# A graph network on one core: dense transfers of 125 partitions cut at partition 120 instead of 112

**Profile.** How to read it: one execution, slowest core, us unless ns; L and a number is a source line. 1 busy time by engine, 2 the same in 40 slices (tenths; PEclk the granted TensorE clock), 3 DMA queues, 4 the chain that set the end, 5 groups by cost and what they waited for, 6 DMA issues and landing times. The chain is left out here.

```text
span 5836.0 us, 57393 instructions
## 1 busy us (share of the span) xinstructions
PE 3144.8 (54%) x14308; PEld 2230.4 (38%) x14308; DVE 2661.5 (46%) x5653; ACT 1572.9 (27%) x3101; POOL 3969.9 (68%) x3511
## 2 busy tenths in 40 slices
PE   3334333333358889897444444438444444366767
PEld 2222222222236776676333333327333333262222
DVE  4333433433346676674444344311222222208998
ACT  0111111111035565564333233211222222202222
POOL 5888888888754454452788888852888888605664
PEclk9555555555578898897555555558555555587878
DMA  6111111111133333332111111126111111176665
GB/s 207 17 17 17 17 17 17 17 17 17 15 89 132 107 121 127 112 115 85 26 18 18 18 18 18 18 44 150 19 19 19 19 19 19 15 177 184 189 174 154
DMA packets 448032, 379.61 MB, mean 65 GB/s; under 512 B 391019, under 2 KB 391519, under 8 KB 426003
## 3 DMA queue, kind: packets, MB, share of 16 engines
q1 hardware_dynamic: 55390, 310.44, 17.5%
q0 software_dynamic: 390400, 67.21, 11.5%
q10 hardware_dynamic: 2088, 0.17, 0.0%
HBM read 218.54 MB, written 156.03 MB: 64 GB/s over the span
## 5 line engine op out<-in xcount | busy, mean ns | idle before, releaser
L1189 PE MATMUL bank<-ident,e_key 125*125 125x125 f32 x1600 | 443.3, 438 | 1294.1 <-DVE same L834 757.7
L438 POOL DMA_INDIRECT agg_tab<-v_buf,s_idx x400 | 805.1, 2013 | 213.5 <-issue 129.3
L438 POOL DMA_INDIRECT y_tab<-v_buf,s_idx x400 | 804.5, 2011 | 156.0 <-issue 108.5
L1189 PEld LDWEIGHTS bank<-ident,e_key 125*125 125x125 f32 x1600 | 368.5, 325 | 1341.4 <-DVE same L834 775.9
L432 POOL DMA_INDIRECT e_buf<-agg_tab,g_idx x400 | 489.9, 1225 | 223.3 <-issue 219.7
L432 POOL DMA_INDIRECT e_buf<-in_x,g_idx x400 | 508.6, 1272 | 171.7 <-issue 121.3
L432 POOL DMA_INDIRECT e_buf<-x_tab,g_idx x400 | 505.7, 1264 | 134.9 <-issue 111.5
L1274 PE MATMUL bank<-w_blk,area 128*125 128x128 f32 x3200 | 505.9, 306 | 0.0
L988 ACT ACTIVATE g_idx<-end_i 125x8 int32 (+1 forms) x150 | 30.9, 208 | 1653.6 <-DMA e_buf<-agg_tab,g_idx 631.0
L1274 PEld LDWEIGHTS bank<-w_blk,area 128*125 128x125 f32 x3200 | 423.8, 206 | 102.0 <-issue 102.0
L485 POOL TENSOR_SCALAR m_stat<-m_stat 125x32 f32<-125x32 f32 (+3 forms) x408 | 93.9, 230 | 525.2 <-DVE m_stat L756 463.2
(11 more groups left out here) (171 smaller groups left out, 7401.7 us busy)
## 6 DMA issues: line engine op xcount, KB each, us to landing
agg_tab<-zeros SPq DMA_DIRECT2D x52, 992.0 KB, 11.6
blk<-agg_tab SPq DMA_DIRECT2D x100, 448.0 KB
area<-agg_tab SPq DMA_DIRECT2D x50, 896.0 KB
y_tab<-zeros SPq DMA_DIRECT2D x26, 992.0 KB, 20.8
area<-y_tab SPq DMA_DIRECT2D x25, 896.0 KB
x_tab<-area SPq DMA_DIRECT2D x25, 896.0 KB
area<-x_tab SPq DMA_DIRECT2D x25, 896.0 KB
out<-blk SPq DMA_DIRECT2D x25, 896.0 KB
```

Source lines behind the costliest of these rows:

```text
L438: g.indirect_dma_start(out=tab[:, :], out_offset=bass.IndirectOffsetOnAxis(ap=s_idx[:, b, e, k:k + 1], axis=0), in_=vals[:, b, k, e, :], i ...
L1189: return t_.matmul(bank[0:P, at_c:at_c + P], e_key[:, b, e, k:k + 1].to_broadcast([P, P]), idp, start=True, stop=True)
```

**Old kernel.**

| | before |
|---|---|
| time, median of 3 runs | 5834.68 us (5827.94 to 5846.25) |
| profiled execution: its span | 5836.0 us |
| busy: TensorE, weight loads | 3144.8 us (54%), 2230.4 us (38%) |
| busy: VectorE, ScalarE, GpSimd | 2661.5 us (46%), 1572.9 us (27%), 3969.9 us (68%) |
| DMA, mean over the span | 65 GB/s, 379.61 MB |
| hardware queue q1 | 55390 packets, 310.44 MB, 17.5% of 16 engines |
| software queue q0 (gathers, scatters) | 390400 packets, 67.21 MB, 11.5% |

**Task.**

```python
edge_index = jnp.stack([src, dst])
h = jnp.maximum(_layernorm(x, axis=-1), 0.0)
x = x + _L0_gnn_ref(h, edge_weight, edge_index, ...)
#   mi, mo = segment sums of ew * h[start], ew * h[end];  h = concat([mi, mo, h])
#   four times: h = tanh(layer_norm(h @ W + b, g, be))
h = jnp.maximum(_layernorm(x, axis=-1), 0.0)
x = x + _L1_gnn_ref(h, edge_index, edge_attr_2, ...)
#   _cgconv twice, over the same edges:
#     z = concat([x[dst], x[src], edge_attr])
#     m = sigmoid(z @ Wf + bf) * softplus(z @ Ws + bs)
#     agg = segment_sum(m, dst);  agg = batch_norm(agg) over all nodes
#     x = relu(agg + x)
return x
```

**Modification.** The one constant that sets where `halves` cuts a transfer goes from 112 to 120. Each pair of DMAs then has 120 and 5 partitions instead of 112 and 13; for 8 KB a partition, that is 960 KB and 40 KB instead of 896 KB and 104 KB. Number, order and waits of the transfers stay as they were.

```diff
@@ -49,7 +49,7 @@
 BLK = 32
 HB = BLK * D // 2
 NB = NCOL // BLK
-KA, KB = 112, P - 112
+KA, KB = 120, P - 120
 MAGIC = float(0x5F3759DF)
```

**Outcome.** Run time went up by 1.3%.

With the cut at 120 the kernel takes 5919.77 us (median of 4 runs, 5902.77 to 5920.76); the kernel before, with one more run, takes 5835.92 us. The ratio is 1.0127, with a 95% interval of 1.0098 to 1.0155: slower by 74 us at the ratio, by 84 us between the medians. The profiled execution after, 5901.0 us, is the shortest of the four runs, so the traces explain a difference of 65 us (5901.0 - 5836.0); where the other runs lose some 17 us more can't be read from it.

A forecast was written before the change was run, and what follows sets the result against it. The prediction took TensorE to bind `d_block` and VectorE to be busy for 321 of 340 us in the last stage. It summed 5835 + 4 (`d_block`) + 16 (last stage) + 2 (first load, last store) = 5857 us, range 5832 to 5884.

The forecast's parts named there:

- The direction: Whole kernel: slower by over 0.3% with a chance of 0.54, within 0.3% 0.40, faster by over 0.3% 0.06.
- In the MLP the DMA share is low, and I add nothing: MLP stage: its low DMA share was taken to mean no added time from the new cut.
- The mechanism forecast: Dense transfers: both begin at the same engine, so the fullest carries 9 rows, not 8; up to one eighth longer.
- the 1.3 us forecast: Last stage: the load that releases GpSimd's L610 after 10.5 us takes one eighth longer, 1.3 us.
- 16 us were forecast: Last stage: the load's delay reaches VectorE once in a pair of blocks, 12 x 1.3 = 16 us.
- 4 us forecast: `d_block`, reads of the aggregate table between the layers: 4 us more for both layers together.
- a DMA share of 0.74 x 9/8 = 0.83 stays under 1: `d_block`: even one eighth longer, transfers leave the DMA share below 1, and TensorE binds.
- 800 weight loads of 192 ns: `d_block`: these loads per layer make about 154 us, the stage's length, so TensorE binds.
- The way to the other side: Whole kernel: rows dealt on between transfers, or delay hidden in VectorE's hold-ups; stays at 5835 us; within 0.3% had 0.40.
- The other way: Last stage: later landing takes GpSimd's L610 off the time VectorE would be held up; kernel stays at 5835 us.

**Why the prediction was wrong.**

**The direction held; the size did not.** It forecast 5857 us, slower, within 5832 to 5884. Measured were 5919.77 us, where the kernel before took 5835.92.

**The main cause.** A dense transfer of 125 rows (one row is one partition's 8 KB) lands later, for two reasons at once. The 120 rows go over 15 engines with 8 rows each where 112 went over 16 with 7, and with the small transfer the fullest engine has 9 rows instead of 8; 15 packets at once were the commonest number in the last stage, where it was 16 before. And the packets of 8 KB take 512 ns instead of 448 ns. Three 1000 KB transfers issued together in the MLP so land after 15.7 us instead of 13.3 us, and VectorE, the engine that waits for the last of them, waits 61.6 us over the stage instead of 27.4 us. The stage grew by 37 of the 65 us between the two traces, which alone could be in part the difference of two executions; but with the new cut in the MLP's transfers alone the kernel was slower by 39 us (ratio 1.0066, 1.0042 to 1.0090).

**The step that failed: "In the MLP the DMA share is low, and I add nothing".** The share (0.35 between 1700 and 2700 us) is a mean over the turns of the MLP's loop, of some 85 us each. Ten of these turns have a burst in them: a load of `y` that waits for VectorE holds a store and a load of `x` behind it in the queue, and then 3 MB are under way at once. The trace of the kernel before already had the sign: nine waits of line 738 for that `x`, 27.4 us together. A load that an engine already waits for passes each us that it loses on; with 2.4 us more (15.7 - 13.3) in each of ten such bursts that is 24 us, and 34 us were measured. The other 10 us come from turns in which VectorE itself was late before (ready 11.7 to 12.8 us after the issue of `y` in four turns, and waiting 0 to 1.1 us), which happened in one turn after; why is not shown.

**The mechanism forecast was right, but half of it.** The prediction took the fullest engine's 9 rows instead of 8, one eighth more, on the assumption that both transfers begin at the same engine. The semaphore writes confirm how many engines each transfer has, and the numbers of packets at once that the two share engines. But the delay in the last stage was 2.4 us on 10.3 us (12.7 us), not the 1.3 us forecast; each packet was slower too, 512 ns instead of 448 ns. Neither half alone explains the times of the other cuts. With a cut at 80 the fullest engine had 8 rows as before, the packets took 534 ns, and the kernel lost 57 us. With a cut at 105 it had 9 rows and the packets took 437 ns, and it lost 14 us. With a cut at 117 it had 10 rows at 384 ns and lost 57 us again; in the last stage its loads landed no later than before (10.0 us against 10.3), so that loss is only in part accounted for.

**The last stage: sum right by luck, term wrong.** 16 us were forecast and 15.6 us measured. But with the new cut everywhere except in the MLP the same stage took 607.1 us, 26.6 us more than before, and with its transfers left at 112 and the new cut in the MLP alone 586.4 us, so the match to 0.4 us is within a spread of 6 to 11 us between executions. The delay was nearly twice as long as forecast; had it come through once in each pair of blocks, as forecast, it would have cost 12 x 2.4 = 29 us. The chain was read rightly: GpSimd's L610 starts when the load lands, and some short VectorE instructions beside GpSimd's are recorded long (one of line 630 took 3.55 us before, ending 0.05 us after GpSimd's L604; the median of the line there is 0.19 us).

**`d_block`: 4 us forecast, 3.3 and 8.3 us measured.** That "a DMA share of 0.74 x 9/8 = 0.83 stays under 1" used a window of 145 us, in which the stage fills only 112 us. In the stage itself the share was 0.97, so the engines were nearly at their limit already. This is the stage in the kernel before (from:to, length, busy us of PE, PEld, DVE, ACT and POOL with counts, clock, DMA share, GB/s):

```profile
3920.00:4033.00 113.00, 102.73 (x803) 95.03 (x804) 0.49 (x2) 0.21 (x1) 16.97 (x15) 0.98 0.97 225
```

The forecast also took 800 weight loads of 192 ns to be 154 us, longer than the stage: such records overlap, and their busy time was 95 us. The size is uncertain by some us: in the kernel with the new cut in the MLP alone, whose `d_block` is as before, the first took 106.7 us and not 112.2 us.

**The way to the other side did not come.** Rows dealt on from one transfer to the next were to leave the time at 5835 us. All 16 engines would then be in use with every cut, but the commonest number of packets at once was 15 with 120 and 13 with 117. And 105 and 117, with packets faster than before (437 and 384 against 448 ns), would have been expected to lose nothing; they lost 14 and 57 us. The other way, that the later landing falls into time in which VectorE would be held up anyway, came in part: of 29 us by twelve delays 15.6 came through in one trace, 26.6 in another.

**What stays open** is what makes packets slow. The Trainium skill, page "SBUF — State Buffer", section "Door 1: The DMA port swizzle", says that the 128 partitions share 16 ports, in groups of four (two groups 32 apart have the same one), and that bandwidth goes with the ports reached. If an engine takes consecutive rows and all step together (an assumption; no record shows it), 15 engines 8 rows apart stand on 8 ports, two on most of them; 16 engines 7 rows apart mostly have a port of their own, and 13 engines 9 rows apart always do. The traces of these three cuts agree with the order that this gives (512, 448 and 384 ns) and with the shape of it: 309 ns is the commonest time everywhere, and with the cut at 120 39.5% took 560 to 680 ns, about twice as long. The cut at 80 doesn't fit: by the same reckoning its 16 engines 5 rows apart stand on 11 or 12 ports and its 15 engines 3 rows apart on 8, which is fewer meetings than with 120, and yet its packets are the slowest, 534 ns. And each cut also changes how many engines run and how far apart their rows lie in the table, so ports, the table's memory, or fewer engines for the same bandwidth can't be told apart; no run here changed one of them alone. The 4 KB packets of `d_block` did not slow down (262 ns before, 258 ns after), which this doesn't explain.

**What to carry to other kernels.**

Ask of a transfer on how many engines it runs, how many rows the fullest has when all pieces of a tensor are laid over each other, and how long a packet takes; the semaphore writes give the first, with the shape the second, and the trace has the packet times. For 125 rows 112 and 13 was the best of the five cuts tried (105 and 20 lost 14 us, the others 57 to 84), and neither the number of rows nor the packet's time alone would have picked the order of the others. And price a slower transfer by the waits that it already ends, in each stage, not by the stage's mean DMA share: a mean of 0.35 hid the costliest burst of this kernel, and a window wider than its stage hid an engine at 0.97.

**What the runs showed of the hardware.**

- The time of a packet of the same 8192 bytes depends on how the rows are cut: 384 ns (117 and 8), 437 (105 and 20), 448 (112 and 13), 512 (120 and 5) and 534 ns (80 and 45) on average, with a minimum of 307 ns in each.
- Two transfers issued one behind the other use the same DMA engines and don't fill those that the first leaves out: the commonest number of 8 KB packets at once in the last stage was 16 with 112 and 13, 15 with 120 and 5, and 13 with 117 and 8.
- TensorE's granted clock in the MLP (1700 to 2700 us) was 0.92 with 105, 0.91 before and with the new cut everywhere but in the MLP, 0.90 with 117, 0.89 with 120 and with 80, and 0.88 with 120 in the MLP alone: lower where VectorE waited over 40 us for its loads, with no order among those with 27 to 33 us. It is a mean of stretches at full and at half clock. The windows before and after (length, busy us of PE, PEld, DVE, ACT and POOL with counts, clock, DMA share, GB/s):

```profile
1700.00:2700.00 1000.00, 897.05 (x5631) 703.31 (x5632) 689.42 (x1003) 580.74 (x937) 465.90 (x1312) 0.91 0.35 118
1700.00:2700.00 1000.00, 884.06 (x5418) 689.96 (x5417) 662.84 (x967) 563.65 (x906) 451.85 (x1266) 0.89 0.38 117
```

What part of the MLP's 37 us comes back through the clock no run here separates.
